# Z turned by transfers, two inner tiles run half by half, and loads and roundings of an 8 core transformer layer moved

## The diff under test

- Z: TensorE's turns of ZH and ZL and ScalarE's copies of them to QZ go away. Two transposing transfers for each tile on the SyncE queue write QZ directly. The turns of P use the two PSUM buffers by themselves.
- Inner tiles 0 and 1 of gate/up run with the first half of the tokens for both tiles, then with the second half for both. The waits of ScalarE and VectorE on gate and up counts follow that order (gu_at).
- Rounding of the eight early FFN pieces moves from n = 66 to 79 to n = 41 to 64, so GpSimd starts the adding transfers of proj sooner. Three of the four proj tiles are added up first, the fourth after them.
- The residual rows x_own get five buffers, three of them in the place of proj tiles. Five of eight are loaded during attention. The next FFN pieces are loaded after the third tile of the projection instead of after the low part of proj.
- Scores of a tile wait for the exponents bank by bank instead of all at once.
- VectorE splits P of tile 1 ahead of the row maximum of tile 2.

```diff
@@ -71,7 +72,7 @@
 WQ_AT = {12 + (5 * w) // 4: w for w in range(DC)}
-RND_A1 = {66: 1, 67: 1, 70: 1, 71: 1, 74: 1, 75: 1, 78: 1, 79: 1}
+RND_A1 = {41: 1, 44: 1, 47: 1, 50: 1, 55: 1, 58: 1, 61: 1, 64: 1}
...
@@ -92,14 +93,12 @@
-TURNS = [("p", *GROUPS[0]), ("p", *GROUPS[1])]
-for _n, (_q, _g) in enumerate(GROUPS):
-    if last_group(_n) and _q:
-        TURNS.append(("z", _q - 1, -1))
-    if _n + 2 < len(GROUPS):
-        TURNS.append(("p", *GROUPS[_n + 2]))
-TURNS.append(("z", NQ - 1, -1))
-TURN = {x: j for j, x in enumerate(TURNS)}
+XO_AT = [0, 1, 2, 3, 4, 3, 4, 3]
+
+
+def gu_at(i, h):
+
+    return 1 + (i + 2 * h if i < 2 else 2 * i + h)
 def build_program():
...
@@ -180,7 +179,7 @@
     R = [at(f"R{i}", 154 + 8 * i, [128, D], F32) for i in range(2)]
     XNH = [at(f"XNH{i}", 170 + 8 * i, [128, D], BF16) for i in range(2)]
     XNL = [at(f"XNL{i}", 174 + 8 * i, [128, D], BF16) for i in range(2)]
-    XO = [at(f"XO{i}", 190 + 8 * i, [128, D], F32) for i in range(2)]
+    XO = [at(f"XO{i}", (2, 10, 18, 198, 190)[i], [128, D], F32) for i in range(5)]
     XT = [at(f"XT{i}", 42 + 32 * i, [128, 4, 2, DC, 128], BF16) for i in range(2)]
     GS = [at(f"GS{i}", 190 + 2 * i, [128, 512], F32) for i in range(2)]
...
@@ -301,14 +300,19 @@
         for i in range(2):
             e.dma_start(out=MSK[i][:], in_=masks[i]).then_inc(s_msk, 16)
-        e.wait_ge(s_psl, 4)
-        e.dma_start(out=XO[1][:], in_=x_own[0]).then_inc(s_xo[1], 16)
-        e.wait_ge(s_t, TURN["p", 7, 3] + 1)
-        e.dma_start(out=XO[0][:], in_=x_own[1]).then_inc(s_xo[0], 16)
+        for q in range(NQ):
+            z_turn(e, q)
+            if q == 1:
+                xo_load(e, 0, s_psl, 1)
+                xo_load(e, 1, s_psl, 2)
+            if q == 2:
+                xo_load(e, 2, s_psl, 3)
+                xo_load(e, 3, s_psl, 4)
+            if q == 6:
+                xo_load(e, 4, s_t, len(GROUPS))
         for t in range(NQ):
-            if t + 2 < NQ:
-                e.wait_ge(s_ra, 4 * (t + 1))
-                e.dma_start(out=XO[(t + 1) % 2][:], in_=x_own[t + 2]).then_inc(s_xo[(t + 1) % 2], 16)
+            if 3 <= t < 6:
+                xo_load(e, t + 2, s_ra, 4 * (t + 1))
             e.wait_ge(s_nh, t + 1)
             e.dma_start(out=XT[t // 4][:, t % 4, 0], in_=XNH[t % 2][:], transpose=True).then_inc(s_th[t % 2], 16)
...
         e.wait_ge(s_yo, 16 * 11)
+    def z_turn(e, q):
+        e.wait_ge(s_zl, q + 1)
+        for hl, src in enumerate((ZH, ZL)):
+            o = (q * 2 + hl) * 512
+            e.dma_start(out=QZ[:, o:o + 512].rearrange("p (j c) -> p j c", c=128), in_=src[:], transpose=True
+                        ).then_inc(s_zd, 16)
+
+    def xo_load(e, t, free, n):
+        e.wait_ge(free, n)
+        e.dma_start(out=XO[XO_AT[t]][:], in_=x_own[t]).then_inc(s_xo[t], 16)
+
     def f1_load(e, g):
         e.dma_start(out=F1[g][:].rearrange("p (i c) -> p i c", c=1024),
...
@@ -396,8 +411,9 @@
             if j + 4 < NP_EARLY:
                 load(j + 4)
-        for r in range(4):
-            for gg in range(4):
+
+        for group in ((0, 1, 2), (3,)):
+            for r, gg in itertools.product(range(4), group):
                 src = proj[(gg + 4 * r) * 128:(gg + 4 * r + 1) * 128, :]
                 if r == 0:
                     if gg == 3:
@@ -406,7 +422,8 @@
                 else:
                     e.wait_ge(s_pj[gg], 16 * r)
                     e.dma_start(out=PRJ[gg][:], in_=src, accum_op=ADD).then_inc(s_pj[gg], 16)
-        e.wait_ge(s_psl, 4)
+
+        e.wait_ge(s_ra, 12)
         for j in range(NP_EARLY, NP_EARLY + 4):
             load(j)
         for j in range(NP_EARLY, NPC):
...
@@ -473,7 +490,7 @@
             if n in EVICT_AFTER:
                 e.wait_ge(s_const, 96)
                 evict_hi(*EVICT_AFTER[n])
-            if n == 64:
+            if n == 38:
                 shift(1, NP_EARLY)
...
@@ -491,16 +508,11 @@
                          scale=1.0, accum_out=RS[q % 2][:, g:g + 1]).then_inc(s_ex, 1)
         def pt_copy(q, g):
-            n, j, w = G0[q] + g, TURN["p", q, g], GW[q][g]
-            e.wait_ge(s_t, j + 1)
+            n, w = G0[q] + g, GW[q][g]
+            e.wait_ge(s_t, n + 1)
             if n >= 3:
                 e.wait_ge(s_pv, n - 2)
-            e.activation(PT[n % 3][:, 0:2 * w], TB[j % 2][:, 0:2 * w], AF.Copy).then_inc(s_ev, 1)
-
-        def zt_copy(q):
-            j = TURN["z", q, -1]
-            e.wait_ge(s_t, j + 1)
-            e.activation(QZ[:, q * 1024:(q + 1) * 1024], TB[j % 2][:], AF.Copy).then_inc(s_ev, 1)
+            e.activation(PT[n % 3][:, 0:2 * w], TB[n % 2][:, 0:2 * w], AF.Copy).then_inc(s_ev, 1)
         expo(0, 0)
...
@@ -527,12 +537,16 @@
                     if not last_group(n) and g < NG[x]:
                         expo(x, g)
             e.wait_ge(s_z, q + 1)
+            if q:
+                e.wait_ge(s_zd, 32 * q)
             e.activation(ZH[:], Z32[:], AF.Copy).then_inc(s_zh, 1)
-        zt_copy(7)
         def norm(t):
             rs, nm = RSTD[:, t % 2:t % 2 + 1], NMR[:, t % 2:t % 2 + 1]
             e.wait_ge(s_rstd, t + 1)
+            if t == 1:
+
+                e.wait_ge(s_zd, 32 * NQ)
             if t >= 2:
                 e.wait_ge(s_th[t % 2], 16 * (t // 2))
...
@@ -545,7 +559,7 @@
         def silu(k):
             i, h = k // 2, k % 2
-            e.wait_ge(s_gm, k + 1)
+            e.wait_ge(s_gm, gu_at(i, h))
             if k >= 2:
                 e.wait_ge(s_f, k - 1)
             e.activation(GS[h][:], bank[4 * (i % 2) + h], AF.Silu, scale=GSC[:, i:i + 1]).then_inc(s_gs, 1)
...
@@ -889,9 +903,12 @@
                 e.wait_ge(s_el, 36)
                 e.wait_ge(s_const, 96)
                 e.wait_ge(s_msk, 32)
-            if q >= 3:
-                e.wait_ge(s_ex, G0[2] if q == 3 else G0[q])
             for g in range(NG[q]):
+
+                if q == 3:
+                    e.wait_ge(s_ex, g + 1)
+                elif q > 3:
+                    e.wait_ge(s_ex, G0[q - 1] + min(g, NG[q - 1] - 1) + 1)
                 w, o = GW[q][g], SCOL[q] + 512 * g
                 out = PSA[:, o:o + w]
                 last = g == NG[q] - 1
...
@@ -937,25 +951,12 @@
                 mm = e.matmul(out, pl, vh, start=False, stop=g == NG[q] - 1 and j == nj - 1)
             mm.then_inc(s_pv, 1)
-        def z_transpose(q):
-            j = TURN["z", q, -1]
-            e.wait_ge(s_zl, q + 1)
-            turn_free(j)
-            tb = TB[j % 2]
-            for k, src in enumerate((ZH, ZL)):
-                for gg in range(4):
-                    mm = e.transpose(tb[:, (k * 4 + gg) * 128:(k * 4 + gg + 1) * 128],
-                                     src[:, gg * 128:(gg + 1) * 128], IDB[:])
-            mm.then_inc(s_t, 1)
-
         scores(0)
         scores(1)
         scores(2)
         p_transpose(0, 0)
         p_transpose(1, 0)
         for n, (q, g) in enumerate(GROUPS):
-            if last_group(n) and q:
-                z_transpose(q - 1)
             values(q, g)
             if n + 2 < len(GROUPS):
...
@@ -997,7 +995,7 @@
                         e.wait_ge(s_th[p], 32 * (h + 1))
                         e.wait_ge(s_tl[p], 32 * (h + 1))
                 elif i == 1:
-                    e.wait_ge(s_ev, len(TURNS))
+                    e.wait_ge(s_ev, len(GROUPS))
                     e.wait_ge(s_z, NQ)
                 elif i >= 2:
                     e.wait_ge((s_gs, s_f)[k], 2 * (i - 2) + h + 1)
...
@@ -1009,11 +1007,9 @@
                     if d == DC - 1:
                         mm.then_inc((s_gm, s_um)[k], 1)
-        gate_up(0, 0, [0])
-        gate_up(0, 1, [0])
-        gate_up(0, 0, [1])
-        gate_up(0, 1, [1])
-        for i in range(1, IC):
+        for h, i, k in itertools.product(range(2), range(2), range(2)):
+            gate_up(i, k, [h])
+        for i in range(2, IC):
             gate_up(i, 0, [0, 1])
             gate_up(i, 1, [0, 1])
```

More of the change, by code:

```diff
@@ L1 @@
 import contextlib
+import itertools
 import numpy as np
@@ L243, in build_program @@
     s_s, s_mx, s_ex, s_rr = sem("scores"), sem("max_ready"), sem("exp_done"), sem("rowsum_ready")
-    s_ph, s_t, s_ev, s_pv = sem("p_split"), sem("pz_transposed"), sem("pzt_copied"), sem("pv_matmul")
-    s_z, s_zh, s_zl = sem("z_scaled"), sem("z_hi"), sem("z_lo")
+    s_ph, s_t, s_ev, s_pv = sem("p_split"), sem("p_transposed"), sem("pt_copied"), sem("pv_matmul")
+    s_z, s_zh, s_zl, s_zd = sem("z_scaled"), sem("z_hi"), sem("z_lo"), sem("z_turned")
     s_pj = [sem(f"proj_in{p}") for p in range(4)]
     s_psh, s_psl = sem("proj_hi"), sem("proj_lo")
-    s_xo = [sem(f"xo_in{p}") for p in range(2)]
+    s_xo = [sem(f"xo_in{p}") for p in range(NQ)]
     s_pm, s_ra, s_var, s_sd, s_rstd = sem("out_matmul"), sem("out_added"), sem("var_ready"), sem("std_ready"), sem("rstd_ready")
@@ L514, in ac @@
                 n = G0[q] + g
-                if last_group(n) and q:
-                    zt_copy(q - 1)
                 if n + 2 < len(GROUPS):
@@ L608, in rnd @@
```

(27 more changed lines are left out.)

## The computation

```
x = layernorm(x + attention(x))     # x: 4 x 2048 x 2048, fp32
x = layernorm(x + ffn(x))
attention: Q = x @ WQ.T + bQ;  K, V = x @ WK.T + bK, x @ WV.T + bV   (4 groups of 128, tiled to 16)
           scores = einsum('btd,bsd->bts', Q, K), causal; attn = softmax(scores) / sqrt(128)
           Z = einsum('bts,bsd->btd', attn, V);  return Z @ proj
ffn:       gate = silu((x @ fp8(gate_w)) * gate_scale);  up = (x @ fp8(up_w)) * up_scale
           return ((gate * up) @ fp8(down_w)) * down_scale           # inner size 6144
```

## Baseline

| what | value |
|---|---|
| time, median of 3 runs | 2650.83 us (2650.04 to 2651.89) |
| the profiled execution: time, span of its slowest core | 2650.82 us, 2649.3 us |
| TensorE busy, idle | 2603.5 us (98%), 45.8 us |
| VectorE, ScalarE, GpSimd busy | 1364.6, 638.4, 226.2 us |
| granted clock of TensorE, mean of each core | 0.995 |
| 100 to 400 us (K, V, Q): TensorE busy | 300 of 300 us |
| 800 to 1000 us (gate, up): TensorE busy, VectorE busy | 200, 154 of 200 us |
| share of the DMA engines, 300 to 400, 400 to 450, 550 to 600, 600 to 650 us | 0.33, 1.03, 0.66, 1.01 |
| from the start of one 512 column matmul to the next | 0.216 us |
| TensorE waits for R (residual added) in all | 4.3 us |
| PRJ<-proj, XF<-x_seq_t, issue to landing, median | 19.1, 5.5 us |

### Profiler output for the unedited kernel

One profiled execution on the slowest core, in us unless ns is written; L12 is line 12 of the kernel. 1 busy time (PEld: TensorE's weight loads), 2 busy tenths in 40 slices (PEclk: granted clock), 3 DMA queues, 4 the chain that ended last, 5 costly groups with the idle time before them and its releaser, 6 DMA issues.

```text
span 2649.3 us, 32720 instructions; the slowest of 8 cores (2643.6 to 2649.3 us)
## 1 busy us (share of the span) xinstructions
PE 2603.5 (98%) x12192; PEld 1186.3 (45%) x12192; DVE 1364.6 (52%) x1665; ACT 638.4 (24%) x791; POOL 226.2 (9%) x421
## 2 busy tenths in 40 slices
PE   8999998898999999999999999999999999999998
PEld 3444444443444444444444444444444444444443
DVE  5634422547777777777777777777730111101111
ACT  4223112433323333233332333323310000000001
POOL 0000001000111111111111111111100000000000
PEclk9999999999999999999999999999999999999999
DMA  9744529149544444444444444444535332654201
GB/s 271 213 127 104 113 54 210 48 122 244 158 133 148 147 139 149 134 146 149 138 147 137 146 149 137 148 138 148 158 121 178 106 96 72 214 195 155 80 16 64
DMA packets 140621, 367.66 MB, mean 139 GB/s; under 512 B 45936, under 2 KB 46192, under 8 KB 132272
## 3 DMA queue, kind: packets, MB, share of 16 engines
q0 software_dynamic: 53840, 210.00, 26.6%
q1 hardware_dynamic: 85616, 154.95, 19.6%
q10 hardware_dynamic: 1008, 0.62, 0.1%
HBM read 301.03 MB, written 56.10 MB: 135 GB/s over the span
## 4 chain that ended last, share of the span: by engine, by line
PE 94%; SPq 2%; DVE 1%; ACT 1%; DVEq 1%; DMA 1%; issue 1%; ACTq 0%
PE PSB L1008 13%; PE PSB L1007 13%; PE PSA L1007 12%; PE PSA L1008 12%; PE PSA L1064 6%; PE PSA L1063 6%; PE PSB L1063 5%; PE PSB L1064 5%; PE PSA L854 2%; PE PSA L855 2%; PE PSA L856 2%; PE PSB L867 2%; PE PSB L868 2%; PE PSB L866 2%; PE PSB L1033 2%; PE PSB L1032 2%
## 5 line engine op out<-in xcount | busy, mean ns | idle before, releaser
L430 ACT ACTIVATE QM<-QW 128x1024 f32<-128x1024 f32 x288 | 304.3, 1057 | 642.9 <-DVE WG L614 289.9
L612 DVE SCALAR_TENSOR_TENSOR QW<-QM,QW 128x1024 f32<-128x1024 f32 x288 | 353.0, 1226 | 23.4 <-issue 1.7
L1007 PE MATMUL PSA<-XT,WG 128*128 128x512 bf16 x768 | 292.6, 381 | 8.0 <-DMA XT<-XNL 6.1
L1008 PE MATMUL PSA<-XT,WG 128*128 128x512 bf16 x768 | 292.6, 381 | 0.0
L1007 PE MATMUL PSA<-XT,WU 128*128 128x512 bf16 x768 | 291.1, 379 | 0.0
L1008 PE MATMUL PSA<-XT,WU 128*128 128x512 bf16 x768 | 291.1, 379 | 0.0
L1007 PE MATMUL PSB<-XT,WG 128*128 128x512 bf16 x768 | 291.1, 379 | 0.0
L1008 PE MATMUL PSB<-XT,WG 128*128 128x512 bf16 x768 | 291.1, 379 | 0.0
L1007 PE MATMUL PSB<-XT,WU 128*128 128x512 bf16 x768 | 291.1, 379 | 0.0
L1008 PE MATMUL PSB<-XT,WU 128*128 128x512 bf16 x768 | 291.1, 379 | 0.0
L1063 PE MATMUL PSA<-WD,F 128*128 128x512 bf16 x720 | 272.9, 379 | 0.0
(11 more groups left out here) (171 smaller groups left out, 3408.0 us busy)
## 6 DMA issues: line engine op xcount, KB each, us to landing
QW<-wgate POOLq DMA_DIRECT2D x96, 512.0 KB, 4.0
QW<-wup POOLq DMA_DIRECT2D x96, 512.0 KB, 5.1
QW<-wdown POOLq DMA_DIRECT2D x96, 512.0 KB, 3.9
WD<-sc_d SPq DMA_DIRECT2D x86, 512.0 KB, 3.4
sc_d<-DO POOLq DMA_DIRECT2D x96, 256.0 KB, 2.9
PRJ<-proj POOLq DMA_DIRECT2D x16, 1024.0 KB, 19.1
XF<-x_seq_t SPq DMA_DIRECT2D x63, 256.0 KB, 5.5
sc_f<-FO SPq DMA_DIRECT2D x54, 256.0 KB, 2.0
```

Of the source, the lines that this page charges most:

```text
L430: e.activation(QM[j % 2][:], QW[j % 4][:], AF.Copy, bias=0.0, scale=SHIFT).then_inc(s_qv, 1)
L612: e.scalar_tensor_tensor(w[:], m[:], MAGIC_MIN, w[:], MAXOP, SUB)
L1007: e.matmul(b[h], w, XT[h][:, :, 0, d, :], start=d == 0, stop=False)
L1008: mm = e.matmul(b[h], w, XT[h][:, :, 1, d, :], start=False, stop=d == DC - 1)
```

## Timing with the edit

The edit saved 0.82% of the run time.

The changed kernel takes 2633.45 us (median of five runs) against 2650.83 us. The ratio of the runs is 0.9918 with a 95% interval of 0.9893 to 0.9944: faster, by 17 us from median to median and by 20 us from profiled span to profiled span. An experiment is read by its stages first, since its time differs from that of the changed kernel by a few us only.

The account below looks back on a forecast made before the run. TensorE, busy 98% of the span, was taken to set the end, so savings ahead of gate/up and down arrive nearly whole. Attention 12.5, gate/up start 8 and projection 2 sum to 22.5 us: 2628 us, range 2619 to 2640 us.

Parts of the forecast that it names:

- the two large terms: Attention, forecast to save 12.5 us, and the start of gate/up, forecast to save 8 us.
- the third, the projection: Projection stage: fewer residual rows move and SyncE's queue issues less; of 4 us of waits for R, 2 us saved.
- Attention: 400 to 500 us: 7 of 12.6 us idle, 4 us of turns and 1.5 us of clock saved, 12.5 us.
- Idle time: TensorE in attention, 400 to 500 us: 7 of 12.6 us idle saved, part moving to the next wait.
- the seven groups of turns: Attention: eight groups of eight turns of Z leave TensorE, about 0.5 us each at full clock, 4 us in all.
- The clock: Attention, 400 to 500 us: granted clock is 0.97 before the change; 1.5 us counted as saved.
- Start of gate/up: Second half's 6.1 us wait for the last XT transfer vanishes with most of the 3.5 us clock loss: 8 us.
- The later rounding of the third inner tile: Gate/up: rounding starts later, but VectorE should finish some microseconds before it is needed.
- The danger named: K, V and Q tiles: early proj and rounding starve TensorE about 1 us at some 30 tiles, giving 2658 us; held unlikely.

## Afterwards

### Why the prediction was right, and which terms were off

The forecast was 2628 us in a range of 2619 to 2640 us; measured were 2633.45 us, and 2650.83 us before. The direction and the two large terms hold; the third, the projection, came out with the wrong sign. The main cause of the outcome: attention became 16.4 us shorter (125.7 to 109.2 us), and 11.5 us of that come from two moves that work only together, turning Z by transfers and adding up proj before attention, so that the DMA engines are free for the turns. With both taken back attention took 120.8 us; with the turns alone taken back 121.2 us; with proj (and the roundings ahead of it) alone taken back 119.5 us.

- Attention, forecast 12.5 us, measured 16.4 us. The mechanism named was right for the most part. Idle time fell by 8.4 us (TensorE's waits in attention add up to 14.4 us before and 6.0 us after) where 7 us were counted, and the seven groups of turns that had stood in this stage were 3.7 us where 4 us were counted for eight. The clock was the term that was too small: it was counted at 1.5 us, and 4.3 us are left over for it. Before, it fell at three places, one of them behind 500 us, where the prediction did not look (us; busy of TensorE; granted clock, DMA share, GB/s):

```profile
430.00:440.00 10.00, 7.84 (x48) 0.83 1.03 213
450.00:460.00 10.00, 9.62 (x47) 0.83 1.03 215
500.00:520.00 20.00, 18.27 (x96) 0.91 0.17 50
```

After, it is 1.00 through the whole stage on the slowest core. The matmuls that run at the lower clock behind a wait come on top of the wait. How the rest of the stage divides is not the same on every core: on three cores of the changed kernel the waits are 4.3 to 5.1 us instead of 5.9 to 6.7 us and the clock is 0.98, and the stage takes 109.2 us there too. So the sum of idle time and clock is firm, the split into the two is that of one core.

- What the sum left out about attention: it held the busy DMA engines of that stretch for a matter of proj alone. With Z by transfers and proj in its old place, one turn took 17.3 us to land instead of 2.5 us, ScalarE waited 10.0 us for it, and only 1.3 us of gain from the turns were left (119.5 against 120.8 us).
- The waits of the scores bank by bank: with them alone taken back attention took 113.2 us, so they are 4.0 us of the 16.4 us. The 0.9 us that remain were not separated.
- Start of gate/up, forecast 8 us, measured 7.1 us. With the half by half order alone taken back the two inner tiles took 64.1 us again instead of 56.9 us, with a wait of 5.4 us for the last XT transfer. The later rounding of the third inner tile, which the prediction expected to end in time, cost nothing: TensorE has no idle time in the two inner tiles or just behind them.
- Projection, forecast a gain of 2 us, measured a loss of 3.9 us. This step failed in its direction. It said that fewer residual rows and a shorter SyncE queue would speed the stage, and it passed over the next FFN loads, which the change moves from 491 us, when the engines had room, to 569 us, amid the transposes. Even with these loads out of the way the stage took 88.0 us against 88.5 us before, so the 2 us were too many as well.

Two queues in the changed kernel show it, first GpSimd's, then SyncE's (start us, us):

```profile
568.90 2.15 POOL L404 DMA_DIRECT2D QW<-wdown  x4 [145.87 <-DVE R L781]
```

```profile
567.81 3.84 SPq L323 DMA_TRANSPOSE XT<-XNL  x1
573.78 7.98 SPq L318 DMA_TRANSPOSE XT<-XNH  x1
581.85 0.74 SPq L321 DMA_DIRECT2D sc_x<-R  x1
```

Four loads of 512 KB go out at 568.90 us. The transpose at 573.78 us needs 7.98 us to issue, against 5.0 us for the median of these before, and so the store of R behind it is issued only at 581.85 us. VectorE may not write the next R into that buffer until that store has landed:

```profile
588.60 0.69 DVE L781 TENSOR_TENSOR R<-PSA,XO 128x512 f32<-128x512 f32 x1 [6.71 <-DMA sc_x<-R]
```

It waits 6.71 us, and TensorE, whose banks it empties, 2.5 us; from there on each tile takes 12.3 to 12.9 us on VectorE against 10.4 us of matmuls, where the kernel before ran at 12.0 us. With these loads alone issued after the seventh tile the same transpose took 1.75 us to issue, the store of R went out at 575.8 us, the wait of 6.71 us was gone and the projection took 88.0 us instead of 92.4 us (85.0 to 90.6 us on the eight cores instead of 88.8 to 92.4 us), which shows the loads to be the cause. It did not help the time, since the same crowding then hit the last transposes and the two inner tiles took 62.5 us instead of 56.9 us.

The Trainium skill, in "DMA: Bandwidth & Descriptors", section "Issuing engines are not separate DMA queues", says that transfers of SyncE, ScalarE and GpSimd run on the same 16 engines and interleave. This trace agrees that the engines are shared: GpSimd's loads at 568.90 us lengthened SyncE's transposes. It does not show an even interleaving there: between 574 and 580 us the engines carried next to nothing but the loads, and a transpose issued at 567.81 us landed only 12.7 us later.

The forecast sum was 22.5 us; the profiled spans differ by 20.2 us (16.4 + 7.1 - 3.9, and 0.5 us elsewhere) and the medians by 17.4 us. So the forecast came so near in part by luck: attention gained 3.9 us more than forecast, the projection 5.9 us less. The profiled execution was the fastest of the changed kernel, 2630.66 us. The projection differs from core to core in it, from 88.8 to 92.4 us, while attention is 109.2 us on all eight, so it is likely that the runs differ in that stage; that is not shown.

The danger named, that the early adding of proj and the rounding in the Q tiles starve TensorE, did not come: it is busy 100 of 100 us in each of the stretches 100 to 200, 200 to 300 and 300 to 400 us, with a DMA share of up to 0.74.

### What to carry to other kernels

Moving a small step from a busy engine to the DMA engines takes it off the path only if those engines are free at that moment: look at the DMA share of the very stretch first, and move bulk transfers out of it in the same change (here 10 of the 12 us hung on it). A transfer that is pushed later lands in some other stage; ask what waits behind it in the same queue, and read the stage table on every core, since the slowest one decides. Where the start of a stage waits for the last piece of its input, running two tiles on the part that is ready is a cheap cover.

### What the runs showed of the hardware

Full DMA engines do not move the same GB/s for every kind of transfer. Three windows of the changed kernel, the first with a transpose alone, the second almost only with a store of R, the third with GpSimd's loads of FFN weights alone (granted clock, DMA share, GB/s at the end):

```profile
564.50:566.50 2.00, 1.00 1.07 206
567.00:569.50 2.50, 1.00 1.05 384
574.50:579.50 5.00, 1.00 0.94 208
```

The engines are full or nearly so in all three, at 206, 384 and 208 GB/s; the adding transfers of proj moved 213 GB/s at a share of 1.03 in 430 to 440 us before the change. In the trace the transpose went in packets of 256 bytes, the store in packets of 8 KB and the loads in packets of 4 KB. The Trainium skill, in "Advanced Engine Details and Errata", section "X-Bar Transpose (TRN2)", states that transposing transfers are as fast as regular ones and expects 350 to 400 GB/s. Here they move 206 GB/s, about half of what the store moves and as much as GpSimd's loads, and the measurement decides.

The time that SyncE's queue needs to issue a transpose is not fixed either. For XT<-XNH of one size it was 1.88 us where the DMA engines had been idle just before (a share of 0.00 in 552 to 553 us), 5.0 us in the median of the kernel before, 7.98 us beside GpSimd's four loads in the changed kernel and 13.15 us where the loads met the last transposes, and everything behind it in the queue, the stores of R too, waited that long.
